# First layer's attention: the loop over token tiles written out as a staggered pipeline of four stages

## What was changed

The loop is written out, eight steps without a hardware loop. On TensorE the body of step i is: scores of step i+1, turning of the probabilities of step i, turning of the rows of step i+2, value products of step i-1. ScalarE copies the rows of step i+2 and then exponentiates step i+1; VectorE takes the maximum of step i+1, copies the probabilities of step i, makes the factors of step i, normalizes step i+3 and adds step i-1. All buffers exist twice, by the parity of the step. The two tiles of a step share one PSUM bank per stage, so that one maximum, one copy of rows and one copy per chunk of probabilities serve both. Row statistics of the new x are taken right behind each addition, and the feed-forward block behind it (made=True) no longer takes them itself. The number and shapes of the matmuls stay.

```diff
--- before.py
+++ after.py
@@ -267,10 +267,10 @@
         wvt, wqk_t = sb("wvt", [P, DC, D]), sb("wqk_t", [P, DC, D])
         keys = sb("keys", [P, DC, BATCH * CTX])
         values = sb("values", [P, BATCH, 2, D])
-        xt = sb("xt", [P, 2, DC, P])
-        probs = sb("probs", [P, 2, CTX])
-        probs_t = sb("probs_t", [P, 2, 2, P])
-        neg_max, total, factor = sb("neg_max", [P, 2]), sb("total", [P, 2]), sb("factor", [P, 2])
+        xt = sb("xt", [P, 2, BATCH, DC, P])
+        probs = sb("probs", [P, 2, BATCH, CTX])
+        probs_t = sb("probs_t", [P, 2, 2, BATCH, P])
+        neg_max, total, factor = (sb(n, [P, 2, BATCH]) for n in ("neg_max", "total", "factor"))
         pa = psum("pa", [P, 2, 512])
         pb = psum("pb", [P, 2, 512])
         pc = psum("pc", [P, 2, 512])
@@ -279,16 +279,14 @@
             "w_loaded", "wv_turned", "wv_kept", "wqk_done", "wqk_kept", "keys_done", "keys_kept"))
         values_done, values_kept, norm_steps, staged, turned, xt_kept = (sem(n) for n in (
             "values_done", "values_kept", "norm_steps", "staged", "turned", "xt_kept"))
-        scored, maxed, exped, probs_turned, probs_kept, out_done, dve_steps = (sem(n) for n in (
-            "scored", "maxed", "exped", "probs_turned", "probs_kept", "out_done", "dve_steps"))
+        scored, maxed, exped, probs_turned, probs_kept, out_done, factored, added = (sem(n) for n in (
+            "scored", "maxed", "exped", "probs_turned", "probs_kept", "out_done", "factored", "added"))
         block = stack.enter_context(nc.Block())
 
-        def steps(engine, run):
-
-
-            with engine.Fori(0, BATCH_TILES - 1) as i:
-                run(i, True)
-            run(BATCH_TILES - 1, False)
+        STEPS = BATCH_TILES
+
+        def in_bank(bank):
+            return bank.rearrange("p (u c t) -> p u c t", u=BATCH, c=DC)
 
         @block.sync
         def _(sp):
@@ -322,39 +320,60 @@
                         ins = pe.matmul(pd[0:rows, b, c * D:(c + 1) * D], chip.ctxt[:, d, at:at + rows], wvt[:, d, :],
                                         start=d == 0, stop=d == DC - 1)
             ins.then_inc(values_done, 1)
+            def turn(i):
+                pe.wait_ge(staged, 2 * i + 2)
+                if i >= 2:
+                    pe.wait_ge(xt_kept, i - 1)
+                for u in range(BATCH):
+                    for c in range(DC):
+                        at = (u * DC + c) * P
+                        ins = pe.transpose(pa[:, i % 2, at:at + P], chip.xn[:, i + u * STEPS, c * P:(c + 1) * P], chip.ident[:])
+                ins.then_inc(turned, 1)
+
+            def score(i):
+                pe.wait_ge(xt_kept, i + 1)
+                if i >= 2:
+                    pe.wait_ge(exped, 2 * i - 2)
+                for u in range(BATCH):
+                    for c in range(DC):
+                        ins = pe.matmul(pb[:, i % 2, u * CTX:(u + 1) * CTX], xt[:, i % 2, u, c, :], keys[:, c, u * CTX:(u + 1) * CTX],
+                                        start=c == 0, stop=c == DC - 1)
+                ins.then_inc(scored, 1)
+
+            def turn_probs(i):
+                pe.wait_ge(exped, 2 * i + 2)
+                if i >= 2:
+                    pe.wait_ge(probs_kept, 2 * i - 2)
+                for c, (row, rows) in enumerate(CHUNKS):
+                    for u in range(BATCH):
+                        at = (c * BATCH + u) * P
+                        ins = pe.transpose(pc[0:rows, i % 2, at:at + P], probs[:, i % 2, u, row:row + rows], chip.ident[:])
+                ins.then_inc(probs_turned, 1)
+
+            def multiply_values(i):
+                pe.wait_ge(probs_kept, 2 * i + 2)
+                if i >= 2:
+                    pe.wait_ge(added, 2 * i - 2)
+                for u in range(BATCH):
+                    for c, (row, rows) in enumerate(CHUNKS):
+                        ins = pe.matmul(pd[:, i % 2, u * D:(u + 1) * D], probs_t[0:rows, i % 2, c, u, :], values[0:rows, u, c, :],
+                                        start=c == 0, stop=c == 1)
+                ins.then_inc(out_done, 1)
+
+            turn(0)
+            turn(1)
             pe.wait_ge(keys_kept, 1)
             pe.wait_ge(values_kept, 2 * BATCH)
-
-            def turn(i):
-                for u in range(BATCH):
-                    pe.wait_ge(staged, i * 2 + (u + 1))
-                    for c in range(DC):
-                        ins = pe.transpose(pa[:, u, c * P:(c + 1) * P], chip.stage[:, u, c * P:(c + 1) * P], chip.ident[:])
-                    ins.then_inc(turned, 1)
-
-            def run(i, more):
-                for u in range(BATCH):
-                    pe.wait_ge(xt_kept, i * 2 + (u + 1))
-                    for c in range(DC):
-                        ins = pe.matmul(pb[:, u, 0:CTX], xt[:, u, c, :], keys[:, c, u * CTX:(u + 1) * CTX],
-                                        start=c == 0, stop=c == DC - 1)
-                    ins.then_inc(scored, 1)
-                if more:
-                    turn(i + 1)
-                for u in range(BATCH):
-                    pe.wait_ge(exped, i * 2 + (u + 1))
-                    for c, (row, rows) in enumerate(CHUNKS):
-                        ins = pe.transpose(pc[0:rows, u, c * P:(c + 1) * P], probs[:, u, row:row + rows], chip.ident[:])
-                    ins.then_inc(probs_turned, 1)
-                for u in range(BATCH):
-                    pe.wait_ge(probs_kept, i * 4 + (2 * u + 2))
-                    for c, (row, rows) in enumerate(CHUNKS):
-                        ins = pe.matmul(pd[:, u, 0:D], probs_t[0:rows, u, c, :], values[0:rows, u, c, :],
-                                        start=c == 0, stop=c == 1)
-                    ins.then_inc(out_done, 1)
-
-            turn(0)
-            steps(pe, run)
+            score(0)
+            for i in range(STEPS):
+                if i + 1 < STEPS:
+                    score(i + 1)
+                turn_probs(i)
+                if i + 2 < STEPS:
+                    turn(i + 2)
+                if i >= 1:
+                    multiply_values(i - 1)
+            multiply_values(STEPS - 1)
 
         @block.scalar
         def _(act):
@@ -364,59 +383,93 @@
             act.mul(keys[:], pc[:, :, 0:BATCH * CTX], D ** -0.5).then_inc(keys_kept, 1)
 
             def keep(i):
+                act.wait_ge(turned, i + 1)
+                if i >= 2:
+                    act.wait_ge(scored, i - 1)
+                act.copy(xt[:, i % 2, :, :, :], in_bank(pa[:, i % 2, :])).then_inc(xt_kept, 1)
+
+            def exponent(i):
+                act.wait_ge(maxed, i + 1)
+                if i >= 2:
+                    act.wait_ge(probs_turned, i - 1)
+                    act.wait_ge(factored, 2 * i - 2)
                 for u in range(BATCH):
-                    act.wait_ge(turned, i * 2 + (u + 1))
-                    act.copy(xt[:, u, :, :], pa[:, u, 0:D].rearrange("p (c t) -> p c t", c=DC)).then_inc(xt_kept, 1)
-
-            def run(i, more):
-                for u in range(BATCH):
-                    act.wait_ge(maxed, i * 2 + (u + 1))
-                    act.activation(probs[:, u, :], pb[:, u, 0:CTX], ACT.Exp, bias=neg_max[:, u:u + 1],
-                                   accum_out=total[:, u:u + 1]).then_inc(exped, 1)
-                if more:
-                    keep(i + 1)
+                    act.activation(probs[:, i % 2, u, :], pb[:, i % 2, u * CTX:(u + 1) * CTX], ACT.Exp, bias=neg_max[:, i % 2, u:u + 1],
+                                   accum_out=total[:, i % 2, u:u + 1]).then_inc(exped, 1)
 
             keep(0)
-            steps(act, run)
+            keep(1)
+            exponent(0)
+            for i in range(STEPS):
+                if i + 2 < STEPS:
+                    keep(i + 2)
+                if i + 1 < STEPS:
+                    exponent(i + 1)
 
         @block.vector
         def _(dve):
             row_statistics(dve, chip, norm_steps, 0, chip.x)
             dve.wait_ge(wv_turned, 1)
             dve.tensor_copy(wvt[:], pa[:, :, 0:D]).then_inc(wv_kept, 1)
+
+            def normalize(i):
+                for u in range(BATCH):
+                    t = i + u * STEPS
+                    dve.tensor_scalar(chip.xn[:, t, :], chip.x[:, t, :], chip.mean[:, t:t + 1], chip.inv_std[:, t:t + 1],
+                                      ALU.subtract, ALU.mult).then_inc(staged, 1)
+
+            def find_max(i):
+                dve.wait_ge(scored, i + 1)
+                if i >= 2:
+                    dve.wait_ge(exped, 2 * i - 2)
+                dve.tensor_reduce(neg_max[:, i % 2, :], pb[:, i % 2, 0:BATCH * CTX].rearrange("p (u k) -> p u k", u=BATCH),
+                                  AX.X, ALU.max, negate=True).then_inc(maxed, 1)
+
+            def make_factor(i):
+                dve.wait_ge(exped, 2 * i + 2)
+                if i >= 2:
+                    dve.wait_ge(added, 2 * i - 2)
+                step = Steps(dve, factored, 2 * i)
```

(67 more changed lines are left out.)

## The program it belongs to

```python
xn = layer_norm(x)                       # 2 x 1024 x 256, no scale or shift
q, k, v = xn @ Wq.T, ctx @ Wk.T, ctx @ Wv.T
p = softmax(q @ k.T / sqrt(256))         # 1024 x 154 for each sequence
x = x + tanh(gate) * (p @ v)
```

## Baseline

| | before |
|---|---|
| median time | 3009.08 us |
| profiled execution's own time | 3013.07 us |
| its span | 3011.3 us |
| TensorE busy | 2703.1 us (90%) |
| VectorE busy | 1862.9 us (62%) |
| ScalarE busy | 1127.3 us (37%) |
| first instruction of the attention's rows on VectorE (first normalizing) | 33.90 us |
| last addition to x in this attention begins | 90.75 us |
| mean granted TensorE clock, 33 to 90 us | 0.76 of full speed |

### Profiler output for the unedited kernel

The page is one execution under the profiler, slowest core; times in us unless marked ns, Lnnn a source line. Parts: engine busy times, 40 slices in busy tenths (PEclk is TensorE's granted clock), DMA queues, the critical chain, the costliest instruction groups (busy, mean ns, idle before and its releaser), DMA issues. The chain is left out here.

```text
span 3011.3 us, 44072 instructions
## 1 busy us (share of the span) xinstructions
PE 2703.1 (90%) x13516; PEld 1937.5 (64%) x13517; DVE 1862.9 (62%) x3076; ACT 1127.3 (37%) x2323; POOL 534.6 (18%) x614
## 2 busy tenths in 40 slices
PE   5797769995998798999969999999999999888997
PEld 4697445544887587999945555665555655456665
DVE  4412568876554535434467888888888888773443
ACT  1232544541321114444434554554554554421111
POOL 0133110000444010000020000000000000017776
PEclk9698769995999788999979999999999999989999
DMA  1343011102232101000011111111111111026655
GB/s 43 109 146 113 16 31 23 26 12 95 84 106 77 60 1 57 28 14 14 1 26 32 27 43 22 35 27 27 35 32 36 26 32 23 13 72 168 157 148 114
DMA packets 151851, 161.99 MB, mean 54 GB/s; under 512 B 40594, under 2 KB 121334, under 8 KB 151478
## 3 DMA queue, kind: packets, MB, share of 16 engines
q1 hardware_dynamic: 114038, 102.40, 12.3%
q0 software_dynamic: 21280, 34.11, 4.8%
q10 hardware_dynamic: 16416, 24.12, 2.3%
HBM read 114.16 MB, written 27.51 MB: 47 GB/s over the span
## 5 line engine op out<-in xcount | busy, mean ns | idle before, releaser
L2118 ACT ACTIVATE l3a_pt<-l3a_banks 128x512 f32<-128x512 f32 (+2 forms) x640 | 360.5, 596 | 379.4 <-PE l3a_banks L2069 372.7
L2203 DVE TENSOR_REDUCE l3a_maxima<-l3a_banks 128x1 f32<-128x1178 f32 x256 | 352.2, 1377 | 116.4 <-PE l3a_banks L2013 115.0
L2250 DVE TENSOR_TENSOR l3a_sums<-l3a_sums,l3a_pt 128x1024 f32<-128x1024 f32 (+2 forms) x288 | 358.3, 1244 | 11.5 <-ACT l3a_pt L2118 2.9
L2068 PE MATMUL l3a_banks<-l3a_q,l3a_k 128*128 128x512 f32 (+2 forms) x640 | 289.4, 452 | 3.6 <-ACT l3a_pt L2118 2.0
L2056 PE MATMUL l3a_banks<-l3a_pt,l3a_v 128*64 128x512 f32 (+2 forms) x1280 | 288.9, 597 | 0.0
L2069 PE MATMUL l3a_banks<-l3a_q,l3a_k 72*128 72x512 f32 (+5 forms) x640 | 253.4, 396 | 0.0
L2280 POOL TENSOR_TENSOR l3a_out_t<-l3a_out,l3a_shared 128x512 f32<-128x512 f32 x32 | 47.1, 1472 | 1016.5 <-DMA l3a_shared<-l3a_inverse 1016.5
L2013 PE MATMUL l3a_banks<-l3a_k,l3a_q 128*128 128x512 f32 (+1 forms) x768 | 203.1, 373 | 14.2 <-DVE l3a_maxima L2203 14.2
L2056 PEld LDWEIGHTS l3a_banks<-l3a_pt,l3a_v 128*64 128x64 f32 (+2 forms) x1280 | 86.1, 136 | 167.6 <-issue 151.1
L2068 PEld LDWEIGHTS l3a_banks<-l3a_q,l3a_k 128*128 128x128 f32 (+2 forms) x640 | 115.7, 181 | 120.0 <-issue 59.7
L2013 PEld LDWEIGHTS l3a_banks<-l3a_k,l3a_q 128*128 128x128 f32 x768 | 140.0, 192 | 70.8 <-DVE l3a_maxima L2203 33.1
(11 more groups left out here) (583 smaller groups left out, 5387.1 us busy)
## 6 DMA issues: line engine op xcount, KB each, us to landing
l3f_w<-in_L_ffn_w SPq DMA_DIRECT2D x96, 256.0 KB, 3.8
l0f_w<-in_L_ffn_W ACTq DMA_DIRECT2D x12, 1024.0 KB, 6.6
l1f_w<-in_L_ffn_W ACTq DMA_DIRECT2D x18, 512.0 KB, 4.5
l2f_w<-in_L_ffn_w SPq DMA_DIRECT2D x16, 512.0 KB, 4.5
l3a_q<-l3a_q SPq DMA_DIRECT2D x64, 128.0 KB
l3a_k<-l3a_k SPq DMA_DIRECT2D x64, 128.0 KB, 2.3
l3a_shared<-l3a_inverse SPq DMA_DIRECT2D x64, 128.0 KB, 3.0
l0f_w<-in_L_ffn_W SPq DMA_DIRECT2D x4, 1024.0 KB, 7.4
```

Of the source, the lines that this page charges most:

```text
L2068: pe.matmul(a.st_bank[0:rows, n % 2, :], a.k1[:, u, h, row:row + rows], a.q1[:, u, h, queries], start=True, stop=False)
L2118: act.activation(a.pt[0:rows, a.pt_slot(u, n), :], a.st_bank[0:rows, n % 2, :], ACT.Exp, bias=bias, scale=scale).then_inc(a.exped, 1)
L2203: dve.tensor_reduce(a.maxima[:, m:m + 1], banks.rearrange("p a b -> p (a b)")[:, 0:KEYS], AX.X, ALU.max).then_inc(a.maxed, 1)
L2250: dve.tensor_tensor(total, total, a.pt[0:rows, slot:slot + 2, :].rearrange("p h q -> p (h q)"), ALU.add).then_inc(a.summed, 1)
```

## A guess before measuring

It took TensorE as nearly the limit at 1.2 GHz and the scores-to-products chain as the bound at 2.4 GHz. Loop gain 13 us, minus 3 for the spell, plus 1 for early rows: 11 us less, 2998 us (2990 to 3005).

## Timing with the edit

Change in run time: -0.71%.

The change takes 2986.73 us (median of 4 runs, 2984.9 to 2989.3) against 3008.95 us (4 runs, 3007.42 to 3013.89) of the kernel before beside it: 22.2 us less, a ratio of 0.9929 (95% interval 0.9913 to 0.9945, which is 16.5 to 26.2 us). The forecast was 11 us less, 2998 us with a range from 2990 us; the change gained twice as much.

A forecast was written before the change was run, and what follows sets the result against it.

The forecast's parts named there:

- TensorE is nearly the limit at 1.2 GHz: Old attention loop: TensorE busy 7.80 of 8.70 us at 1.2 GHz; at 2.4 GHz, 5.54 of 8.50 us, engines awaiting the chain.
- A step of 4.8 us at full clock: New attention loop: TensorE's groups sum to 4.5 us, VectorE about 4.5 us; 4.8 us taken a step, 38 us for eight.
- 4 us to fill and drain: Attention loop's start and end: 4 us added to 38 us for eight steps, giving 42 us instead of 55.2 us.
- A first spell at half clock of some 14 us probably stays: Start of the new attention loop: 8.3 us a step at 1.2 GHz, giving back up to 6 us; priced at 3 us.
- 1 us won by turned rows before the loop: Ahead of the attention loop: turning rows before the values are ready saves 1 us.
- Statistics dropped from the feed-forward block buy almost nothing: Feed-forward block: dropping 5.3 us of statistics gains almost nothing, since VectorE waits 5.41 us for routing products anyway.
- The strongest way to the other side: Attention loop: clock stays at 1.2 GHz throughout, loop some 65 to 70 us, time about 3020 us; slower given 0.05.
- the forecast's loop: Attention loop: 42 us instead of 55.2 us at full clock, with 3 us put on the half-clock spell.

## Afterwards

### Why the prediction was wrong in its size

The forecast had the right direction for the right reason, with half of the gain: 11 us less was forecast and 22.2 us were measured. The cause of the gain is the attention loop, which went from 55.2 to 30.6 us, 24.6 us less. Nearly every TensorE product now needs only work begun a step earlier, so TensorE hardly waits: a step takes the 3.66 us that its products take start to start, and its clock is 1.00 throughout. Kernels that change one thing each show what the old loop lost:

- **Half clock, 8.6 us.** The old loop ran partly at a granted clock of 0.50. With products added that nobody reads, in the places where TensorE waited, the old loop kept a clock of 1.00 and took 46.6 us.
- **The hardware loop, 4.1 us.** Written out with nothing else changed, the old step took 5.34 instead of 5.92 us at full clock, in seven steps of eight.
- **Overlap, about 12 us,** the remainder: steps of 3.66 instead of 5.34 us. With the changed kernel's scores put back into their own step TensorE waited 1.84 us for the exponentials in every step, a step took 5.69 us, and the kernel 3008.09 us, against 3006.79 us of the kernel before beside it; with the value products put back into theirs, a step took 4.66 us and the kernel 2995.13 us, against the same 3006.79 us. The merged VectorE instructions are a small part of it: with an instruction per tile again the loop took 32.9 us, 2.3 us more.

The split holds in this order only. The old loop merely written out took 46.3 us in its trace, because it was also at half clock for a shorter time, and no kernel had both the loop written out and its waits filled.

The forecast's steps, in turn:

- *TensorE is nearly the limit at 1.2 GHz, and at 2.4 GHz the chain of scores, maximum, exponential, turning, copy and products is.* Right: with the clock held at 1.00 the old step still took 5.92 us, and reopening the chain from scores to exponentials cost 1.84 us of waiting a step.
- *A step of 4.8 us at full clock: TensorE's four groups add up to 4.5 us, and VectorE comes close to it.* This is the term that failed most. The step is 3.66 us, 29.3 us in eight instead of 38: 8.7 us missed. The lengths of TensorE's groups include ends that the next group already covers: in the new step they add up to 4.31 us, but start to start to 3.66 us. That is 0.65 us of the 1.14 us missed in a step; some 0.2 us more are rows of the old kernel that were longer than the new ones, and 0.3 us were an allowance for gaps, which the new step does not have. The Trainium skill says this of single matmuls ("TensorE: Matmul & The Clock Gate", section "Step-by-step: what each phase is for"): the drain of one overlaps the filling of the next, so that a stream costs less than the sum of latencies. The trace agrees, with 0.65 us of overlap in a step of four groups. VectorE's 4.5 us was too much as well: the profile after shows it busy 3.59 us of a step, with merged instructions; with an instruction per tile again it was busy 4.07 us of a step of 4.21 us. That TensorE sets the new step is shown by leaving out half of the scores' sum, which shortened it to 3.13 us at first, while taking the statistics off VectorE left it at 3.66 us.
- *4 us to fill and drain.* It was 1.3 us (30.6 less eight times 3.66): 2.7 us missed.
- *A first spell at half clock of some 14 us probably stays, 3 us on average.* None came; the clock was 1.00 from first scores to last products. (The spell was priced at 8.3 us a step; twice the forecast's own 4.5 us would have been 9.0 us.) Even with TensorE held idle for 5.0 us ahead of the loop, the clock was 0.50 for the first scores only and the loop 1.6 us longer. Such a spell is what the old loop had, where TensorE was busy for 7.80 of 8.70 us at half clock. Why the old loop needed longer to recover than this is not settled.
- *1 us won by turned rows before the loop.* From the start of the value products that make the values to the first scores it was 6.4 us before (28.91 to 35.32) and 5.2 us after (26.57 to 31.73): right.
- *Statistics dropped from the feed-forward block buy almost nothing, because VectorE waits 5.41 us there for the routing products anyway.* Right: the wait became 11.14 us, and with the statistics put back it was 5.62 us and the step still 3.66 us.
- *The strongest way to the other side, a dense loop that stays at 1.2 GHz.* It did not happen, and where TensorE was held idle for 5.0 us and the loop did start at 0.50, it was back at 1.00 within 5 us.

Together 8.7, 2.7 and 3 us are the 14.4 us between the forecast's loop (45 us with its spell) and the 30.6 us measured. The timed gain, 22.2 us with an interval of 16.5 to 26.2 us, holds the 24.6 us of the loop.

### What to carry to other kernels

Where a loop is to become TensorE-bound, read its cost from the starts of successive groups at the same clock, not from the sum of their lengths; that sum was 0.65 us too long here in 3.66. Price the clock as a term of its own: stretches at half clock had cost this loop 8.6 us, and a cheap test is to fill the waits with products that nobody reads. In a chain over three engines, put the longest open piece a step ahead first. Here that was scores to exponentials: with the rows turned two steps ahead and the value products a step behind, but the scores in their own step, the kernel took 3008.09 us, no less than the kernel before beside it (3006.79 us). Turning the rows further ahead was not tested alone.

### What the runs showed of the hardware that was not expected

- TensorE can be busy all the time and still be granted half its clock: 20.30 of 20.30 us at 0.51 in the feed-forward block's turnings and 8-column routing products. One 512-column bf16 product behind each turned tile, three more ahead of the first routing and four fp32 ones at the end of the attention held it at 1.00 and made the stretch 4.9 us shorter, though they are more work. These runs do not separate the turnings from the narrow products or from the wait over the barrier, which the four cut from 2.75 to 1.17 us.
- The hardware loop cost 0.58 us in a step of 5.92 us, and it showed as VectorE's lateness: TensorE's wait for normalized rows was 1.31 us with it and 0.73 us without.
- A fall of the clock after 5.0 us of idling lasted less than 5 us into dense work (0.50 over the window from 36.3 to 40.5 us, with TensorE busy 4.14 of 4.20 us). In the old loop it was 0.50 over a window of 7.95 us (45.36 to 53.31) of which TensorE was busy 7.80 us. Why the two differ is not settled.
- Waits did not bring the clock down at once: with 1.84 us of waiting in every step it was 1.00 for the first 31.8 us of the loop, and 0.50 at its end.
